# Forty extra matmuls ahead of the first key block of a four-layer attention kernel

## The diff under test

Before the first key block (u = 0), and before it waits for the split key weights, TensorE now waits for the context of the first two streams (FIRST = 2) and then issues forty matmuls with that context as both operands (128 rows, 77 weight columns, 154 moving columns, float16) into the bank of the first key block. Nothing reads them: the key block's first matmul has `start=True` and overwrites them. No other engine's program changes.

```diff
@@ -223,6 +223,7 @@
     GQA_SPLITS = R + KC + 3
     CONSTS = 5
+    WARMING = 40
     SMALL = 5
@@ -1473,6 +1474,10 @@
                 u, w, ct = kq * NOC + c, kq // 2, ctx_four[kq % 2]
                 b = bank_for("mk", u)
+                if u == 0:
+                    pe.wait_ge(sems["ct_lo"], FIRST)
+                    for _ in range(WARMING):
+                        pe.matmul(ring[0:S, b, 0:2 * S].rearrange("p (n s) -> p n s", s=S), ct[:, HI, 0, 0, 0:S], ct[:, HI, 0, 0:2, 0:S], start=True, stop=True)
                 for name, count in split_of(w, "Wk"):
                     pe.wait_ge(sems[name], count)
                 pe.wait_ge(sems["ct_lo"], FOUR * (kq % 2 + 1))
```

## The computation

```python
# layers 0, 2: 16 heads of 8, 4 key/value heads
xn = rmsnorm(x, norm_w)
q, k, v = xn @ wq, cond @ wk, cond @ wv
attn = softmax(einsum('btgrd,bsgd->bgrts', qg, k) * scale)
x = x + einsum('bgrts,bsgd->btgrd', attn, v).reshape(B, T, 128) @ wo
# layers 1, 3: 16 heads of 64
q, k, v = x @ Wq, ctx @ Wk, ctx @ Wv
logits = einsum('bhqd,bhkd->bhqk', q, k) * scale + col_bias
x = softmax(logits) @ v @ Wo + bo + x
```

## Where the time went without the edit

| | us |
|---|---|
| median of 3 runs | 274.3 |
| lowest, highest | 274.08, 276.53 |
| profiled execution, its own time | 274.86 |
| its span on the slowest core (core 4) | 273.1 |
| spans of the 8 cores | 267.4 to 273.1 |
| busy over the span: TensorE, VectorE | 231.2 (85%), 231.3 (85%) |
| busy over the span: ScalarE, GpSimd | 212.2 (78%), 216.5 (79%) |

### Its profile

How to read it: one execution, slowest core, us unless ns; L and a number is a source line. 1 busy time by engine, 2 the same in 40 slices (tenths; PEclk the granted TensorE clock), 3 DMA queues, 4 the chain that set the end, 5 groups by cost and what they waited for, 6 DMA issues and landing times.

```text
span 273.1 us, 10740 instructions; the slowest of 8 cores (267.4 to 273.1 us)
## 1 busy us (share of the span) xinstructions
PE 231.2 (85%) x4072; PEld 196.0 (72%) x4072; DVE 231.3 (85%) x598; ACT 212.2 (78%) x450; POOL 216.5 (79%) x309
## 2 busy tenths in 40 slices
PE   1106965588999997999999999999999999899695
PEld 1104744376888986897888888988898889698584
DVE  3821699798999999999899999999899989857852
ACT  2585897296999997898889988997979798858522
POOL 8289779297999998699899997788997869675230
PEclk9999997797999999999999999999999999999979
DMA  3954722727599985979979989879988999999780
GB/s 93 263 150 153 189 48 50 170 82 130 95 146 174 163 156 106 149 103 240 177 143 136 138 140 114 158 80 163 130 152 137 143 112 169 158 143 148 125 166 19
DMA packets 118824, 37.62 MB, mean 138 GB/s; under 512 B 111955, under 2 KB 117185, under 8 KB 118773
## 3 DMA queue, kind: packets, MB, share of 16 engines
q1 hardware_dynamic: 118645, 36.93, 79.2%
q0 software_dynamic: 128, 0.00, 0.0%
HBM read 7.85 MB, written 0.52 MB: 31 GB/s over the span
## 4 chain that ended last, share of the span: by engine, by line
PE 65%; DVE 10%; DMA 8%; POOL 7%; issue 5%; SPq 3%; ACT 1%; POOLq 0%; ACTq 0%
PE ring L1381 39%; PE ring L1507 7%; PE ring L1578 7%; DMA turned<-p_parts 5%; PE ring L1562 3%; PE ring L1442 3%; PE ring L1457 2%; DMA turned<-in_mask_S_fk_dram 2%; DVE max_g L1170 2%; POOL wk_m L532 2%; DVE wv_g L1031 1%; PE ring L1424 1%; DVE k_four L1034 1%; DVE early L1245 1%; DVE probs_g L1177 1%
## 5 line engine op out<-in xcount | busy, mean ns | idle before, releaser
L532 POOL TENSOR_TENSOR p_parts_g<-probs_g,p_parts_g 128x640 f16<-128x640 f32 (+1 forms) x32 | 42.7, 1356 | 12.3 <-ACT probs_g L840 12.3
L532 POOL TENSOR_TENSOR p_parts<-probs_m,p_parts 128x462 f16<-128x462 f32 (+1 forms) x48 | 45.1, 944 | 8.8 <-ACT probs_m L899 8.8
L1381 PE MATMUL ring<-ctx_four,wk_m 128*128 128x308 f16 x192 | 34.2, 317 | 16.3 <-POOL wk_m L532 13.2
L1381 PE MATMUL ring<-wv_m,ctx_four 128*103 128x512 f16 (+1 forms) x144 | 36.8, 394 | 2.6 <-DVE wv_m L1031 2.6
L1381 PEld LDWEIGHTS ring<-ctx_four,wk_m 128*128 128x128 f16 x192 | 18.9, 103 | 23.0 <-issue 13.4
L745 ACT ACTIVATE q_m<-ring 128x512 f16<-128x512 f32 x32 | 19.0, 597 | 11.6 <-PE ring L1381 10.7
L1381 PEld LDWEIGHTS ring<-wv_m,ctx_four 128*103 128x103 f16 (+1 forms) x144 | 18.2, 131 | 13.0 <-issue 4.0
L893 ACT ACTIVATE p_parts<-probs_m 128x462 f16<-128x462 f32 (+1 forms) x48 | 26.1, 544 | 1.3 <-DMA turned<-p_parts 0.8
L532 POOL TENSOR_TENSOR v_tile<-v_copy,v_tile 103x512 f16<-103x512 f32 (+1 forms) x24 | 27.0, 1126 | 0.0
L1214 DVE TENSOR_REDUCE max_m<-ring 128x6 f32<-128x462 f32 (+1 forms) x48 | 26.4, 577 | 0.7 <-PE ring L1507 0.7
L1221 DVE TENSOR_TENSOR probs_m<-ring,max_m 128x462 f32<-128x462 f32 (+1 forms) x48 | 26.2, 574 | 0.0
(11 more groups left out here) (156 smaller groups left out, 659.8 us busy)
## 6 DMA issues: line engine op xcount, KB each, us to landing
st_m<-in_L_xattn_Wk_dram SPq DMA_DIRECT2D x4, 512.0 KB, 5.7
st_m<-in_L_xattn_Wv_dram SPq DMA_DIRECT2D x4, 512.0 KB, 4.2
st_m<-in_L_xattn_Wq_dram SPq DMA_DIRECT2D x2, 512.0 KB, 6.1
st_m<-in_L_xattn_Wo_dram SPq DMA_DIRECT2D x2, 512.0 KB, 9.0
v_fourth<-v_tile SPq DMA_DIRECT2D x8, 105.6 KB
p_tg<-p_parts_g SPq DMA_TRANSPOSE x48, 3.3
turned<-p_parts SPq DMA_TRANSPOSE x48, 4.3
out_dram<-x_nat SPq DMA_DIRECT2D x8, 64.0 KB, 2.9
```

Of the source, the lines that this page charges most:

```text
L532: return pool.tensor_tensor(out, in_, hi, ALU.subtract)
L1381: ins = pe.matmul(out, a(x), b(y), start=(i == 0), stop=(i == len(passes) - 1))
```

## On the chip

Change in run time: +1.7%.

The changed kernel took 278.5 us (median of 4 runs, 278.21 to 280.88), beside 275.05 us for the kernel before. The ratio is 1.0166, with a 95% interval of 1.0124 to 1.0209: about 1.7% slower.

What follows compares the result with a forecast made beforehand. TensorE was taken to wait until 22.89 us for GpSimd's low part of the first key weights, hiding the added matmuls. The sum was 274.3 + 0 - 0; it predicted 274.1 us, range 272.3 to 275.5.

Steps and rivals of the forecast that it cites:

- The warm-up is lost in the gap: Before the first key block: warm-up stops about 5.8 us earlier; a gap nearly twice 3.14 us should lose all of it.
- Forty matmuls take at most 5.7 us: Ahead of the key-weights wait, from 11.25 us: forty at 0.143 us each, at most 5.7 us, TensorE free by about 17.
- Were the clock held, at most 2.3 us would be gained: Stretch from 22.89 to 28 us at the fast pace: at most 2.3 us sooner, making about 272.2 us, within 1%.
- Bank, weights wait and all other engines are untouched, so nothing is delayed: the added cost on the path is zero: TensorE's 13.20 us wait before 22.89 us: the forty matmuls fit inside it and add 0 to the path.
- The slower way that it named: Altered start shifts later idle gaps or transfers; a stretch such as 44.6 to 55 us stays slow, about 277.5 us; slower chance 0.05.

## Afterwards

### Why the prediction was wrong

It forecast no difference (274.1 us, range 272.3 to 275.5, 5% for slower by over 1%). The kernel took 278.5 us, beside 275.05 for the kernel before: 1.7% more.

**The main cause.** The forty matmuls are eighty instructions, and they move the places in TensorE's program at which the next 16 KB of it are fetched by DMA. Near the end, where nothing hides the transposes by DMA (which turn the softmax's result for the value matmuls), a fetch then falls into two transposes on TensorE's path: they take 5.5 and 5.1 us instead of 4.5 and 4.3 (mean of 8 cores). On core 3 TensorE idles for 2.62 us where it ran on before, its clock falls to the lower of its two levels (1.2 and 2.4 GHz) behind that wait, and again behind two waits at the very end, and blocks of 24 output matmuls that took 1.50 us take 2.17 and 2.77.

The work of a core is 16 items, counted from 0. The 8 cores lost 3.8 us on average. By item 14 they were 0.5 us ahead; 2.5 us were lost between it and the last softmax reduction (the first stretch), and 1.8 us behind that (the second). In the first stretch the transposes themselves are later. In the second they are not (they land 6.0, 7.7 and 9.0 us after that reduction begins, before 5.8, 7.8 and 9.0): there the waits of TensorE have moved from item 14 into the last item, and the output block behind them took 2.3 to 2.8 us on all 8 cores instead of 1.50.

The proof is a kernel with eighty instructions that wait for something long there and no extra matmul: 281.2 us, ratio 1.020 (1.014 to 1.026) to the kernel before, with the same loss in both stretches (2.8 and 2.0 us). With the same matmul work in 26 instructions it took 274.4 us, 0.993 (0.989 to 0.998), and with 128 matmuls, 256 instructions or exactly one fetch block, 274.2 us, 0.993 (0.989 to 0.998). Core by core the transposes follow the fetch: over the profiled executions of all eight kernels the first of the two transposes took 5.2 to 6.0 us on the 28 cores where a fetch began 0.6 to 3.6 us after its issue, and 3.8 to 4.9 on the 36 others. So it is neither the number of instructions nor the work in them, but where the fetches come to lie. The Trainium skill states the unit: "Advanced Engine Details and Errata", section "ISA Cache", has lines of 16 KB, 256 instructions. The trace agrees: 33 packets of 16 KB on the instruction queue for 8562 instructions.

**"The warm-up is lost in the gap": right.** The prediction read from the kernel's own 3.14 us gap, with its slow key block behind it, that a longer gap would undo the warm-up. It ended at 15.7 us, 7.02 us of idleness followed where it had put 5.8, and the first key block took 1.70 us as before. With 128 matmuls, which left 1.77 us of gap, that block took 0.96 us.

**"Forty matmuls take at most 5.7 us": right.** They took 5.11 us.

**"Were the clock held, at most 2.3 us would be gained": right in size.** Held by 128 matmuls, the first softmax reduction of the kernel came 1.8 us earlier, and the kernel took 0.7% less (0.2 to 1.2%). But the 1.8 us were gone by item 12, where both kernels were at 218.9 us, and the kernel with thirteen wide matmuls measured 0.993 too without an earlier start. So no run shows that the warm start shortened the whole.

**"Bank, weights wait and all other engines are untouched, so nothing is delayed: the added cost on the path is zero": wrong.** This is the step that failed. It counted engines, banks and semaphores, and left out that the instructions themselves have to be brought in over the same DMA engines as the transposes. The added matmuls cost nothing where they stand: at item 12 both kernels were at 218.9 us. The cost arises 230 us later. The page of the kernel before had the row for it (the instruction queue, 33 packets, 0.8% of the DMA engines' time), and 0.8% on average said nothing of a fetch at the wrong moment.

**The slower way that it named (277.5 us, idle gaps or transfers shift and a stretch stays at the lower clock) was near in time and in form, but with the wrong place and the wrong start of the chain.** It gave 44.6 to 55 us as its example and an altered start of the work as the cause; there the mean granted clock of the 8 cores was 0.65 in both kernels, and by item 4 (109.7 against 110.0 us) no time was lost. With eighty instructions that only wait, and so no early work at all, the loss was the same. The lower clock that cost time came at 248 and 264 us (core 3), each time behind a wait for a transpose. A chance of 5% was too small for a kernel whose last 30 us hang on DMA latency and clock.

**What stays open.** That this transpose takes about 1 us longer with a fetch in its way is seen in the traces; how the two share the DMA engines was not taken apart, and why the waits moved from item 14 into the last item was not followed step by step. The changed kernel with 176 more waiting instructions, so that the fetches lie as before, got its old end back (4.6 and 4.2 us for the transposes, 11.5 and 17.3 us for the two last stretches), but took 277.8 us, since it was 2.2 us late by item 14. Five of its 8 cores, before only one, had a stretch at the lower clock between 60 and 80 us; whether that is the whole reason was not settled. The 0.993 of the two kernels with thirteen and 128 matmuls is not explained either: the profiled executions have mean spans of 271.2 and 270.0 us beside 269.7 before.

### What to carry to other kernels

Instructions added or removed anywhere in a long unrolled program shift every later instruction fetch, so a change can cost 1 to 2% (here 1.7 and 2.0) in a stage that it doesn't touch; compare milestones of the two traces before looking at the changed place, and test with fillers that do no work. Make sure in the instruction count that the fillers are in the program: no-operations were dropped, repeats of a finished wait were kept, two to an instruction. And a warm-up has to last until its user starts: of 5 us ending 7 us early nothing was left, while behind 10 us ending 1.8 us early the first key block ran at the fast pace. Even then the 1.8 us won at the start were gone by item 12 of 16.

### What the runs showed of the hardware

- TensorE's program came in packets of 16 KB, each about 1 us on its DMA engine (0.9 to 1.8 in the kernel before), some 7 us apart in the busy part. The same transpose took 5.2 to 6.0 us on the 28 cores where such a packet began 0.6 to 3.6 us after its issue, and 3.8 to 4.9 us on the 36 others.
- Behind a DMA wait of 2.62 us in a busy stretch the granted clock was 0.64 on average over the 4 us from 248 us on; behind one of 1.06 us, at the same step of the kernel with thirteen wide matmuls, the output matmuls ran at the fast pace. In the changed kernel the same held on the four cores that waited 1.12 to 1.25 us there.
- When 160 repeats of a long fulfilled wait stand in a row, TensorE's queue holds eighty instructions for them, and these start about 0.106 us apart.
